# Self-attention scores and feed-forward modulation contracted over all 128 rows, and the first query half's scores over its own 112 keys

## The diff under test

The low keys get a buffer of their own for each head, whose other 64 rows are filled with zeros once by GpSimd; the scores with low keys then contract all 128 rows of the queries. The first query half contracts 112 keys in place of 224 (the right 112 columns were causally masked and never read). In the feed-forward stage `bs` and `uT` have 128 rows instead of 48, of which GpSimd zeroes all once; loads and copies write the first 48. The `passed` semaphores, which nothing waits for, are made once for the program and not in each stage.

```diff
-        k_low = sb("k_low", [P, 2, BW], F32R)
+        k_low = sb("k_low", [P, 2, 2, BW], F32R)
...
-                    keys, rows = slice(s.bi * S, (s.bi + 1) * S), high_rows[s.head]
+                    wait(pe, k_zero, 2)
                     for qt in range(2):
-                        nc.tensor.matmul(ps_s[s.u % 2][0:TS, qt * S:(qt + 1) * S], queries[:, qt * TS:(qt + 1) * TS],
+                        kw = (qt + 1) * TS
+                        keys = slice(s.bi * S, s.bi * S + kw)
+                        nc.tensor.matmul(ps_s[s.u % 2][0:TS, qt * S:qt * S + kw], queries[:, qt * TS:(qt + 1) * TS],
                                          k_high[:, s.spar, s.head, keys], start=True, stop=False)
-                        last = nc.tensor.matmul(ps_s[s.u % 2][0:TS, qt * S:(qt + 1) * S], queries[rows, qt * TS:(qt + 1) * TS],
-                                                k_low[rows, s.spar, keys], start=False, stop=True)
+                        last = nc.tensor.matmul(ps_s[s.u % 2][0:TS, qt * S:qt * S + kw], queries[:, qt * TS:(qt + 1) * TS],
+                                                k_low[:, s.spar, s.head, keys], start=False, stop=True)
...
+            for h in range(2):
+                nc.gpsimd.memset(k_low[low_rows[h], :, h].bitcast(F32), 0.0).then_inc(k_zero, 1)
+            pool.wait_ge(k_zero, 2)
             nc.gpsimd.memset(probT[:, 0, :, 0, :].bitcast(F32), 0.0).then_inc(zeroed, 1)
...
-        bs = sb("bs", [3 * R, 2, P], F32R)
-        uT = keep["uT"]
+        bs = sb("bs", [P, 2, P], F32R)
+        uT = sb("uT", [P, T], F32R)
...
+                if isinstance(n, int) and n == 0:
+                    sp.wait_ge(bs_zero, 1)
                 wait_alone(sp, gate_done, (n - 1) * BLK, passed["sp"])
-                sp.dma_start(bs[:, k % 2].bitcast(F32), dram["b_stack"][bass.ds(f, 1)].rearrange("o k n -> (o k) n")).then_inc(bs_in[k % 2], 16)
+                sp.dma_start(bs[0:3 * R, k % 2].bitcast(F32), dram["b_stack"][bass.ds(f, 1)].rearrange("o k n -> (o k) n")).then_inc(bs_in[k % 2], 16)
...
+            nc.gpsimd.memset(bs[:].bitcast(F32), 0.0).then_inc(bs_zero, 1)
+            nc.gpsimd.memset(uT[:].bitcast(F32), 0.0).then_inc(uT_zero, 1)
             with pool.Fori(1, 2 * NF + 1) as n:
                 weights.scale(pool, n + HP, "ln2")
...
-                nc.scalar.activation(uT[:, i * BW:(i + 1) * BW], ps_d[i][0:3 * R, 0:BW], ACT.Copy).then_inc(uT_ready, 1)
+                act.wait_ge(uT_zero, 1)
+                nc.scalar.activation(uT[0:3 * R, i * BW:(i + 1) * BW], ps_d[i][0:3 * R, 0:BW], ACT.Copy).then_inc(uT_ready, 1)
```

More of the change, by code:

```diff
@@ L305, in cross @@
             sem(n) for n in ("zT_done", "zT_hi", "zT_lo", "zT_out", "v_done", "v_hi", "v_lo", "v_out", "ha_ready"))
-        passed = {n: sem("passed_" + n) for n in ("sp", "pool", "dve")}
+        passed = keep["passed"]
         block = ctx.enter_context(nc.Block())
@@ L704, in self_attention @@
         pt_done, pt_hi, pt_lo, pv_done, o_added, zeroed, acc_zero = (sem(n) for n in ("pt_done", "pt_hi", "pt_lo", "pv_done", "o_added", "zeroed", "acc_zero"))
+        k_zero = sem("k_zero")
         sums_done, sums_ready, attn_ready = sem("sums_done"), sem("sums_ready"), sem("attn_ready")
-        passed = {n: sem("passed_" + n) for n in ("sp", "pool", "dve")}
+        passed = keep["passed"]
         block = ctx.enter_context(nc.Block())
@@ L896, in quarter @@
                         wait(dve, qk_hi, pair * (HIGH * NB) + (HIGH * blk + (4 + h + 1 if i else 2 * (h + 1))))
-                        high, out = (q_stack, q_stack[low_rows[h], blk % 2, h]) if i else (k_high, k_low[high_rows[h], blk % 2])
+                        high, out = (q_stack, q_stack[low_rows[h], blk % 2, h]) if i else (k_high, k_low[high_rows[h], blk % 2, h])
                         nc.vector.tensor_tensor(out, ps_p[i][h * HD:(h + 1) * HD, 0:BW],
@@ L978, in ffn @@
             sem(n) for n in ("gate_done", "up_done", "silu_ready", "prod_ready", "hid_hi", "hid_lo", "down_done", "added", "out_done"))
-        mod_ready, u_ready, u_hi_ready, u3_ready, uT_done, uT_ready = (
-            sem(n) for n in ("mod_ready", "u_ready", "u_hi_ready", "u3_ready", "uT_done", "uT_ready"))
+        mod_ready, u_ready, u_hi_ready, u3_ready, uT_done, uT_ready, bs_zero, uT_zero = (
+            sem(n) for n in ("mod_ready", "u_ready", "u_hi_ready", "u3_ready", "uT_done", "uT_ready", "bs_zero", "uT_zero"))
         ADDS = JT * 2
-        passed = {n: sem("passed_" + n) for n in ("sp", "pool", "dve")}
+        passed = keep["passed"]
         block = ctx.enter_context(nc.Block())
@@ L1180, in program @@
         keep = {
+            "passed": {n: sem("passed_" + n) for n in ("sp", "pool", "dve")},
             "ident": sb("ident", [P, P]),
@@ L1201, in program @@
         weights.parts = sb("w", [P, 2, 2, 2, DC, P], F32R)
-        keep["uT"] = sb("uT", [3 * R, T], F32R)
         z_first = sb("z_first", [P, NT // 2, 2, DC, TS], F32R)
```

## The program it belongs to

```python
x = x + xattn(layernorm(x), ctx_2048, mask)
x = x + ffn(layernorm(x), ...)
def ffn(hidden_states, ...):                    # 16 heads of 64, F = 4096, R = 16
    residual = hidden_states
    x = _rmsnorm(hidden_states, ln1_w)
    attn = _attention(x, Wq, Wk, Wv, Wo)        # causal, q @ k.T / 8, softmax, @ v, @ Wo.T
    mod = MOD_SCALE * jnp.tanh(attn @ A)
    h = _rmsnorm(residual, ln2_w)
    gate = jax.nn.silu(h @ W_in_base.T + mod * (h @ A) @ B)
    up = h @ W_up_base.T
    return residual + gate * up @ W_down.T
```

## Baseline

| what | value |
|---|---|
| time, median of 3 | 3004.2 us |
| span of the profiled execution | 3005.1 us |
| mean granted TensorE clock, profiled execution | 0.980 |
| PE busy | 2905.2 us (97%) |
| DVE busy | 1358.4 us (45%) |
| ACT busy | 855.9 us (28%) |
| L806 scores with high keys, 128 rows, 224 columns | 256 matmuls, 316 ns each |
| L808 scores with low keys, 64 rows, 224 columns | 256 matmuls, 358 ns each |
| L827 values, 112 rows, 224 columns | 512 matmuls, 289 ns each |
| L1054 modulation, 48 rows, 448 columns | 128 matmuls, 472 ns each |
| L1066 gate, 128 rows, 448 columns | 3072 matmuls, 366 ns each |

### Its profile

The page is one execution under the profiler, slowest core; times in us unless marked ns, Lnnn a source line. Parts: engine busy times, 40 slices in busy tenths (PEclk is TensorE's granted clock), DMA queues, the critical chain, the costliest instruction groups (busy, mean ns, idle before and its releaser), DMA issues.

```text
span 3005.1 us, 39507 instructions
## 1 busy us (share of the span) xinstructions
PE 2905.2 (97%) x14104; PEld 2474.8 (82%) x14104; DVE 1358.4 (45%) x2644; ACT 855.9 (28%) x1615; POOL 322.9 (11%) x216
## 2 busy tenths in 40 slices
PE   6888987999999999999999999999999999999999
PEld 4777875888888788888888888888888888888887
DVE  4766763666666633333333333333333333333333
ACT  3555552555555521111111111112111111111110
POOL 0001001000000021111111111102111111111110
PEclk8999998999999899999999999999999999999999
DMA  7667667200000031111111111134111111111111
GB/s 244 210 207 217 224 206 222 82 21 21 21 21 22 1 142 43 57 64 50 43 56 63 51 43 56 56 123 173 57 51 56 50 52 55 56 50 44 58 61 56
DMA packets 86368, 254.18 MB, mean 85 GB/s; under 512 B 9200, under 2 KB 29600, under 8 KB 85888
## 3 DMA queue, kind: packets, MB, share of 16 engines
q1 hardware_dynamic: 80640, 227.31, 23.1%
q0 software_dynamic: 5632, 25.69, 2.4%
HBM read 219.15 MB, written 33.82 MB: 84 GB/s over the span
## 4 chain that ended last, share of the span: by engine, by line
PE 65%; issue 0%; DVE 0%
PE ps_u L1075 22%; PE ps_g L1066 21%; PE ps_d L1090 20%; PE ps_g L1054 2%; PE ps_d L1046 0%; DVE out_acc L1154 0%
## 5 line engine op out<-in xcount | busy, mean ns | idle before, releaser
L1075 PE MATMUL ps_u<-z_first,w 128*128 128x448 f32 x3072 | 659.0, 370 | 0.0
L1066 PE MATMUL ps_g<-z_first,w 128*128 128x448 f32 x3072 | 647.9, 366 | 1.5 <-PEq L674 1.5
L1075 PEld LDWEIGHTS ps_u<-z_first,w 128*128 128x128 f32 x3072 | 566.7, 188 | 72.2 <-issue 27.8
L1090 PE MATMUL ps_d<-wd,hid 128*128 128x512 f32 x2688 | 617.6, 390 | 4.0 <-issue 4.0
L1066 PEld LDWEIGHTS ps_g<-z_first,w 128*128 128x128 f32 x3072 | 578.5, 188 | 51.6 <-issue 1.8
L1090 PEld LDWEIGHTS ps_d<-wd,hid 128*128 128x128 f32 x2688 | 505.5, 188 | 109.7 <-issue 4.7
L657 POOL TENSOR_TENSOR w_raw<-w_raw,ln 128x1024 f32<-128x1024 f32 x146 | 276.8, 1902 | 2169.4 <-DMA w_raw<-in_w_in 1798.5
L1141 DVE TENSOR_TENSOR prod<-gate,ps_u 128x448 f32<-128x448 f32 x128 | 79.5, 621 | 920.7 <-PE ps_u L1075 918.7
L1154 DVE TENSOR_TENSOR out_acc<-ps_d,out_acc 128x512 f32<-128x512 f32 x448 | 309.6, 691 | 271.3 <-PE ps_d L1090 271.3
L1112 ACT ACTIVATE gate<-ps_g 128x448 f32<-128x448 f32 x128 | 69.8, 545 | 962.3 <-PE ps_g L1054 962.3
L1117 ACT ACTIVATE hid<-prod 128x448 fp32r<-128x448 f32 x128 | 74.0, 578 | 597.7 <-DVE prod L1141 597.7
(11 more groups left out here) (131 smaller groups left out, 2573.5 us busy)
## 6 DMA issues: line engine op xcount, KB each, us to landing
w_raw<-in_w_in SPq DMA_DIRECT2D x65, 512.0 KB, 3.3
w_raw<-in_w_up SPq DMA_DIRECT2D x65, 512.0 KB, 4.4
wd_raw<-in_w_down SPq DMA_DIRECT2D x65, 512.0 KB, 3.2
ctT_raw<-in_ctxT SPq DMA_DIRECT2D x64, 375.0 KB, 10.2
ctx_raw<-in_ctx SPq DMA_DIRECT2D x48, 500.0 KB
zT_dram<-zT POOLq DMA_DIRECT2D x16, 896.0 KB, 5.5
xa<-in_x SPq DMA_DIRECT2D x16, 448.0 KB, 14.6
xb<-in_x SPq DMA_DIRECT2D x16, 448.0 KB, 11.8
```

Of the source, the lines that this page charges most:

```text
L1066: nc.tensor.matmul(ps_g[b][:, 0:BW], gu[:, k % 2, 0, u, c, :], z(v, c), start=(c == 0 and i == 0), stop=False)
L1075: last = nc.tensor.matmul(ps_u[b][:, 0:BW], gu[:, k % 2, 1, u, c, :], z(v, c), start=(c == 0 and i == 0), stop=(c == DC - 1 and i == 2))
L1090: last = nc.tensor.matmul(ps_d[(k // 2 * ADDS + at) % 4][:], hid[:, k + g, u, j * P:(j + 1) * P], wd[:, k + g, v, h * 512:(h + 1) * 512], ...
```

## On the chip

Change in run time: -4.0%.

| kernel | median us | ratio to the kernel before | 95% interval |
|---|---|---|---|
| before | 3003.97 (4 executions) | 1 | |
| after | 2884.16 (2880.74 to 2886.41, 4 executions) | 0.9601 | 0.9589 to 0.9613 |

What follows compares the result with a forecast made beforehand. The prediction took TensorE's own path to bound both self-attention and feed-forward. From 3004 us it took 76 for the scores and 38 for the modulation and added 3 for waits: 2893 us, between 2870 and 2922.

Steps and rivals of the forecast that it cites:

- TensorE sets the time in both places: Self-attention and feed-forward: TensorE is busy without a gap, so what a matmul holds back its successor counts in full.
- The scores pay for the changes between 128 and 64 rows: Self-attention scores: four matmuls go from 1.05 to 0.46 us, 0.59 us less per unit, 76 us over 128 units.
- The prediction's way to end slower: Zero rows hide nothing, full-row loads and VectorE waits add 0.1 us a unit: near 3017 us; slower by over 0.2%: 0.02.
- equal rows: Scores: with equal rows weight loads can again be hidden, which gives most of the 0.59 us per unit.
- The columns' term: Scores, first query half: the halved columns alone give about 0.05 us a unit.
- The waits in self-attention: Self-attention: shorter units leave VectorE busy 76%, its work uneven between quarters; 3 us allowed against the gain.
- The modulation's term: Feed-forward, gate to modulation to up matmul: 0.70 us becomes two ordinary steps of 0.40, 0.30 us less 128 times, 38 us.
- The GpSimd fills: Zero fills on GpSimd: a few, some microseconds, ahead of their first use and mostly hidden.

## Looking back

### Why the prediction was right, and where it was not

The main cause of the 119.8 us is that TensorE no longer goes from matmuls of 128 rows to matmuls of 64 or 48 rows and back. With the zero rows in the scores alone the kernel took 2935.3 us, 66.7 us less than the kernel before; with the zero rows in the modulation alone 2949.9 us, 52.1 us less. Together that is 118.8 us, the whole of the gain within its error.

- **TensorE sets the time in both places: right.** It was busy for 100.00 of 100 us in the middle of self-attention before. Of the time that fell away between matmuls, 72.3 of 88.3 us came off self-attention, and 48.4 us came off the feed-forward stage.
- **The scores pay for the changes between 128 and 64 rows: right.** Four score matmuls took 1.05 us and take 0.41 us; the prediction said 0.46. With only the order of the four changed, so that two 64-row matmuls stood together, the kernel took 2968.35 us, 33.7 us less, and the second of the two started 0.10 us after the first, where a change costs 0.2 to 0.3 us. The few rows are not slow; going from 128 rows to 64 and back is. The load of the weights behind a change starts only with its own matmul, whereas with 128 rows throughout it starts 0.04 to 0.20 us ahead. The prediction's way to end slower, that narrow columns or the change of tile hold up the successor, falls too: with the zero rows alone the scores still alternate between the tiles of high and low keys, over 112 weight columns, and the four take 0.41 us.
- **The prediction's "equal rows": too narrow.** With 96 rows in the modulation, between neighbours of 128, the kernel took 2885.46 us against 2884.16 with 128. So rows need not be equal; 48 (in the modulation) and 64 (in the scores) beside 128 pay, and 96 do not. Sizes between 64 and 96 were not tried.

  The Trainium skill, "TensorEngine Tiling (Array Packing)", lists three row settings of the array (128, 64 and 32 rows, section Tiling Modes) and says that a change of mode drains TensorE (Key Properties). The traces agree with it: 48 and 64 rows fit the setting of 64, 96 and 112 only that of 128, and the load of the 48-row modulation began together with its matmul (both at 2002.31 us of the span), where that of 128 rows begins 0.20 us ahead. In which setting a matmul ran, and whether TensorE drained, no row here shows.
- **The columns' term: wrong as a part of the sum.** The prediction gave the halved columns about 0.05 us of the 0.59 us per unit, 6 us in all. On top of the zero rows they are worth nothing that can be measured: the kernel after with all 224 keys took 2886.04 us against 2884.16 (3001.38 and 3003.97 us before, in their two series). The weight loads of the four matmuls start 0.10 us apart with either width. With the halved columns alone, on the kernel before, it took 2993.01 us, 9.0 us less, which is 0.07 us a unit.
- **The waits in self-attention: under-sized.** The prediction allowed 3 us. TensorE's waits in that stage, without the first load of z, rose from 5.1 to 15.9 us. A unit became 0.69 us shorter (0.64 in the scores, 0.05 in the transposes behind them, which the prediction left out), and of 0.69 x 128 = 88.3 us only 72.3 us came off: 10.8 us stayed in waits and some 5 us are not assigned. The prediction's 76 - 3 = 73 us met this by luck, through two errors that cancel: the unit gained 12 us more in all, and 13 us more of it were lost.
- **The modulation's term: under-sized, and the miss that reached the total.** The prediction counted the two intervals beside the modulation, 0.30 us, 38 us in all; the trace shows 48.4 us from the first gate matmul to the last modulation, 0.38 us each. With the zero rows in the modulation alone it was 52.1 us. The missing 0.1 us is the interval behind: the first up matmul after the modulation, which lasted 0.47 us in the kernel before where an ordinary one lasts 0.37, also delays the second. 24 up matmuls took 4.98 us to the next gate matmul before and take 4.89 us now.
- **The GpSimd fills: right.** The first scores begin 17.3 us after the first projection after the change (489.0 to 506.3) and 16.9 us before it (490.7 to 507.6), and in that stretch TensorE waited for loads of z and for no fill. From the first gate matmul to the first modulation it is 14.1 us in both.

The forecast of 2893 us was 9 us too high. The modulation's term, 38 us where 48.4 us came off, is the step that was off in the end; the two misses in self-attention cancelled.

### What to carry to other kernels

Where a matmul of 48 or 64 rows stands between matmuls of 128 on a TensorE that is never idle, count the whole delay, including the interval behind the first matmul after it: here 0.38 us for one of 48 rows and 448 columns. Fill it with zero rows to 96 or 128 (96 were as good in the modulation), or, where there is no room for them, put the short ones side by side: in the scores that alone gave 33.7 us, where the zero rows alone gave 66.7. Do not count on trimmed columns before the distance between matmuls has been read: with 128 rows throughout, 112 instead of 224 moving columns saved nothing, as the matmuls started 0.10 us apart on average either way.

### What the runs showed of the hardware

- 96 rows beside 128 are free in the modulation (2885.46 us against 2884.16 with 128); 48 there and 64 in the scores are not. It had been expected that any difference of rows costs, about 50 us here.
- Weight loads of 112 columns started 0.10 us apart whether the matmuls had 112 or 224 columns.
- Two pauses of TensorE appeared near 726 and 729 us of the span of the kernel after, and two more near 846 and 849 us, of 1.35 to 1.7 us each:

```profile
725.81 1.40 PE L795 MATMUL ps_k<-z_first,w 128*128 128x448 f32 x5 [1.70 <-DVE q_stack L904]
728.87 2.77 PE L795 MATMUL ps_k<-z_first,w 128*128 128x448 f32 x7 [1.66 <-issue]
```

  The first of each pair lie 120.7 us apart; 32 units, which are one turn of the loop over head pairs, take 113.6 us at 3.55 us each, and the pauses come on top. The three other kernels with zero rows in the scores (those alone, with 96 rows in the modulation, with all keys) have both pairs too, 120.1 to 120.8 us apart. With the zero rows in the modulation alone, where a unit still takes 4.25 us, there are two shorter pauses, of 0.60 and 0.53 us, 136.8 us apart, and 32 such units take 136.0 us. So the pauses stand at the loop's turn. What makes them there is open; no run tried it. The granted clock from 720 to 740 us was 0.83, from 840 to 860 us 1.00 after similar pauses.
